# A three-block transformer kernel with an expm rotation: the MLP reordered by halves, the loads and the projections of the modulation put in order of need

**Profile.** How to read it: one execution, slowest core, us unless ns; L and a number is a source line. 1 busy time by engine, 2 the same in 40 slices (tenths; PEclk the granted TensorE clock), 3 DMA queues, 4 the chain that set the end, 5 groups by cost and what they waited for, 6 DMA issues and landing times.

```text
span 489.1 us, 12917 instructions
## 1 busy us (share of the span) xinstructions
PE 369.7 (76%) x5529; PEld 254.7 (52%) x5529; DVE 276.1 (56%) x922; ACT 117.6 (24%) x222; POOL 125.7 (26%) x234
## 2 busy tenths in 40 slices
PE   1485659794788898889489755875899479887786
PEld 1443337383677787779138323553376233455436
DVE  5435664348899975666842678766311534465421
ACT  1000000200120012222121048752223044553030
POOL 5321112012333332132323273012121231052103
PEclk9998665555585657779799885999899575889799
DMA  8800004729300000000000300000000000000001
GB/s 213 198 0 0 1 0 114 167 52 206 119 4 3 4 5 3 3 5 3 0 1 2 127 0 1 3 1 3 0 2 0 1 0 0 1 3 1 1 0 50
DMA packets 13272, 15.87 MB, mean 32 GB/s; under 512 B 5640, under 2 KB 11504, under 8 KB 12896
## 3 DMA queue, kind: packets, MB, share of 16 engines
q1 hardware_dynamic: 11932, 14.37, 11.8%
q10 hardware_dynamic: 1284, 0.68, 0.6%
HBM read 13.83 MB, written 1.22 MB: 31 GB/s over the span
## 4 chain that ended last, share of the span: by engine, by line
PE 56%; DVE 29%; issue 5%; DMA 4%; ACT 3%; POOL 2%; ACTq 0%; POOLq 0%; DVEq 0%
PE ps L737 6%; PE ps L419 5%; PE ps L551 5%; PE ps L783 5%; DMA x<-x_in_dram 4%; PE ps L557 3%; PE ps L639 3%; PE ps L321 3%; PE ps L315 3%; PE ps L330 2%; DVE probs L853 2%; PE ps L300 2%; PE ps L626 2%; PE ps L301 2%; DVE xn L989 2%
## 5 line engine op out<-in xcount | busy, mean ns | idle before, releaser
L1494 POOL TENSOR_TENSOR probs<-RD,dg 64x2 f32<-64x2 f32 x32 | 26.5, 829 | 150.2 <-DVE W L889 150.2
L1478 POOL TENSOR_TENSOR x<-x,delta 128x144 f32<-128x144 f32 x48 | 23.7, 494 | 117.3 <-DVE delta L1179 60.6
L315 PE MATMUL ps<-W,ident 64*64 64x66 f32 x128 | 19.5, 296 | 43.3 <-DVE W L889 41.1
L737 PE MATMUL ps<-xmT,w 128*128 128x512 f32 (+1 forms) x60 | 33.8, 701 | 17.2 <-DVE xmT L1022 17.2
L315 PEld LDWEIGHTS ps<-W,ident 64*64 64x64 f32 x128 | 14.4, 191 | 52.4 <-DVE W L889 45.2
L1547 POOL COPY vexp<-qkv 32x144 f32<-32x144 f32 x64 | 24.2, 378 | 47.7 <-ACT qkv L1352 44.0
L551 PE MATMUL ps<-wq,xmT 128*128 128x432 f32 x48 | 31.1, 781 | 6.1 <-issue 4.0
L851 DVE TENSOR_SCALAR probs<-ps 128x1 f32<-128x1 f32 (+1 forms) x32 | 5.0, 156 | 49.0 <-PE ps L330 47.6
L1393 ACT ACTIVATE probs<-probs 128x512 f32<-128x512 f32 (+1 forms) x24 | 13.5, 561 | 76.0 <-DVE probs L1111 76.0
L783 PEld LDWEIGHTS ps<-w,hT 128*128 128x128 f32 (+1 forms) x240 | 29.6, 190 | 2.3 <-issue 2.3
L783 PE MATMUL ps<-w,hT 128*128 128x144 f32 (+1 forms) x240 | 30.3, 287 | 0.0
(11 more groups left out here) (205 smaller groups left out, 807.1 us busy)
## 6 DMA issues: line engine op xcount, KB each, us to landing
gates<-gate_scratch SPq DMA_DIRECT2D x12, 288.0 KB, 6.3
w<-fc_w_dram SPq DMA_DIRECT2D x3, 576.0 KB, 5.6
hT<-ada_w_dram SPq DMA_DIRECT2D x3, 540.0 KB, 5.0
wq<-qkv_w_dram SPq DMA_DIRECT2D x3, 432.0 KB, 6.6
gates<-rot_w_dram SPq DMA_DIRECT2D x1, 1280.0 KB, 12.9
w<-fc_w_dram SPq DMA_DIRECT2D x3, 360.0 KB, 6.0
EF<-rot_w_dram SPq DMA_DIRECT2D x1, 640.0 KB, 14.9
EG<-rot_w_dram SPq DMA_DIRECT2D x1, 640.0 KB, 18.2
```

The lines of the kernel that those rows point to most:

```text
L315: mm = pe.matmul(ps[0:R, 7, ROW2 * i:ROW2 * i + R + 2], ident[0:R, k + i:k + i + 1].to_broadcast([R, R]), W[0:R, k:k + R + 2], start=True, ...
L737: pe.matmul(ps[0:rows, fc1_bank(h, m), :], w1[:, s, 0, m * P:m * P + rows], xmT[:, 0, HTOK * h:HTOK * (h + 1)], start=True, stop=False)
L1478: g.tensor_tensor(x[:, t, :], x[:, t, :], delta[:, t % 4, :], ALU.add).then_inc(done, 1)
L1494: link(g.tensor_tensor(isd[:, pair], RD[0:R, pair], dg[0:R, 2:3].to_broadcast([R, 2]), ALU.pow))
```

**Starting point.**

| | before |
|---|---|
| device time, median of 3 (us) | 491.81 (486.1 to 497.57) |
| profiled execution, its time (us) | 491.04 |
| its span (us) | 489.1 |
| PE busy | 369.7 us, 76% |
| DVE busy | 276.1 us, 56% |
| ACT busy | 117.6 us, 24% |
| POOL busy | 125.7 us, 26% |
| mean granted TensorE clock | 0.783 |
| chain that ended last | PE 56%, DVE 29%, issue 5%, DMA 4%, ACT 3%, POOL 2% |

**Reference program.**

```
def block(x, c, ...):                       # L0, L1, L3
    shift_msa, scale_msa, gate_msa, shift_mlp, scale_mlp, gate_mlp = split(silu(c) @ w_ada + b_ada, 6)
    x = x + gate_msa * attention(layernorm(x) * (1 + scale_msa) + shift_msa)   # 16 heads of 9
    h = gelu((layernorm(x) * (1 + scale_mlp) + shift_mlp) @ w1 + b1)           # 144 -> 576
    return x + gate_mlp * (h @ w2 + b2)                                       # 576 -> 144

def rotation(x, cond, P, W, b):             # L2
    U, _ = qr(P)                            # P is 144x64
    R = expm(A), A skew, its upper triangle silu(cond) @ W.T + b      # 64x64 for each sequence
    z = x @ U
    return x + (z @ R - z) @ U.T

x = block(x, L0); x = block(x, L1); x = rotation(x, L2); x = block(x, L3)
```

**Change tried.** The MLP goes by halves: `fc1` of the first half (its small group included), transposes of the second half, `fc2` of the first four tiles, `fc1` of the second half, `fc2` of the last four. The norm of the next block's first half stands between the gates of the two halves in the first block, and its transposes and modulation inside the last `fc2` tiles. PSUM banks are handed out anew for that, and the attention output of the last two blocks gets two banks in turn instead of one. x is loaded on SyncE's queue, right behind the first modulation weights, and the other early loads wait for the ones ahead of them; before, x was the last load of ScalarE's queue, beside all others. The chain does one step ahead of the first norm instead of three, so its last steps come two places later. The MLP's part of the first modulation is computed in the first block's attention. In the last block the remaining four qkv tiles go in two pairs. The modulation of the MLP's first half stands one step earlier in the last two blocks' attention. The clearing of `vexp` on GpSimd moves from the first block's MLP to the second block.

```diff
 REM = 32
-CH_START, CH_L1 = 3, 0
...
         ATT0 = T + 6
-        FC2_BANK = (2, 3)
-        FC1_ORDER = [(0, m) for m in range(MC - 1)] + [(0, MC - 1), (1, MC - 1)] + [(1, m) for m in range(MC - 1)]
+        FC2_BANK = (3, 6)
         QKV_FIRST = (T, T, HT)
-        QKV_BANK = [[3 + t % 4 if t < QKV_FIRST[n] else 7 for t in range(T)] for n in range(NB)]
-        O_BANK = (2, 3, 3)
...
         cf = [1.0 / factorial(i) for i in range(9)]
         EX0, EX1 = (3, 4), (5, 6)
         K_ACT = 3
 
         def fc1_bank(h, m):
-            return 3 + m if m < MC - 1 else 1 + h
+            return ((4, 5, 6, 0, 3), (4, 5, 0, 2, 1))[h][m]
 
         def x_updates(n):
 
...
             sp.dma_start(adaw[:, 0], ada_w[0]).then_inc(ld_ada[0], 16)
+            sp.dma_start(x[:], x_in.rearrange("(t p) f -> p t f", p=P)).then_inc(ld_x, 16)
+            sp.wait_ge(ld_ada[0], 16)
             sp.dma_start(wq[:, 0], qkv_w[0]).then_inc(ld_wq[0], 16)
-            sp.dma_start(adaw[:, 1], ada_w[1]).then_inc(ld_ada[1], 16)
+            sp.wait_ge(ld_x, 16)
             sp.dma_start(kmask[:], head_mask).then_inc(ld_const, 16)
             sp.dma_start(sgn[:], skew).then_inc(ld_const, 16)
             sp.dma_start(gb[:], qk_gb).then_inc(ld_const, 16)
             sp.dma_start(m01[:], pair_mask).then_inc(ld_const, 16)
+            sp.wait_ge(ld_wq[0], 16)
+            sp.dma_start(adaw[:, 1], ada_w[1]).then_inc(ld_ada[1], 16)
             sp.dma_start(rotw0, rot_w[:, :, 0:2048]).then_inc(ld_rot[0], 16)
             for kc in range(2):
                 sp.dma_start(rotw1[kc], rot_w[:, kc, 2048:4096]).then_inc(ld_rot[1], 16)
 
-            sp.wait_ge(ada_ps, 1)
+            sp.wait_ge(ada_ps, 2)
             sp.wait_ge(gseq_ps, 1)
             sp.wait_ge(pads_set, 1)
             sp.dma_start(adaw[:, 0], ada_w[2]).then_inc(ld_ada[2], 16)
...
 
-            def modulation(n):
+            def modulation(n, kinds=(0, 1, 3, 4)):
+
                 pe.wait_ge(ld_ada[n], 16)
-                if n >= 1:
-                    pe.wait_ge(ada_sb, n)
+                if n or 3 in kinds:
+                    pe.wait_ge(ada_sb, n + 1)
                 w = adaw[:, n % 2]
                 for i, kind in enumerate((0, 1, 3, 4)):
+                    if kind not in kinds:
+                        continue
                     chunked(ps[:, 6, i * SEQ:(i + 1) * SEQ], lambda kc, k: w[0:k, kc, kind * D:kind * D + P],
                             lambda kc, k: sT[0:k, kc, :], padded=False)
-                for i, kind in enumerate((3, 4)):
...
+                                           w[0:k, kc, kind * D + D - REM:kind * D + D], sT[0:k, kc, :],
...
                     pe.wait_ge(silu_done, 1)
-                    modulation(0)
+                    modulation(0, (0, 1))
                 if n == 2:
                     rotate()
-                ln_transpose(2 * n, 0)
+                if n != 1:
+                    ln_transpose(2 * n, 0)
                 pe.wait_ge(ld_wq[n], 16)
 
                 def qkv_main(t):
                     pe.wait_ge(mod_done, 4 * n + t // HT + 1)
-                    if t > QKV_FIRST[n]:
-                        pe.wait_ge(qkv_sb, T * n + t)
+                    if t > QKV_FIRST[n] + 1:
+                        pe.wait_ge(qkv_sb, T * n + t - 1)
                     elif 4 <= t < QKV_FIRST[n]:
                         pe.wait_ge(qkv_sb, T * n + t - 3)
                     elif n >= 1 and t < 4:
...
                     if t == 0:
-                        pe.wait_ge(qkv_sb, T * n + QKV_FIRST[n])
+                        pe.wait_ge(qkv_sb, T * (n + 1))
...
+                    if t >= 2:
+                        pe.wait_ge(gated1, T * n + t - 1)
                     for c in range(2):
-                        mm = pe.transpose(ps[0:C, O_BANK[n], c * P:(c + 1) * P], o[:, t % 2, c * C:(c + 1) * C], ident[:, :])
+                        mm = pe.transpose(ps[0:C, O_BANK[n][t % 2], c * P:(c + 1) * P], o[:, t % 2, c * C:(c + 1) * C], ident[:, :])
                     mm.then_inc(oT_ps, 1)
 
                 def project(t):
                     pe.wait_ge(oT_sb, T * n + t + 1)
                     if t == 0:
                         pe.wait_ge(ld_w[n], 16 * 3)
-                    chunked(ps[:, O_BANK[n], 0:D], lambda kc, k: oT[0:k, t % 2, kc, :],
+                    chunked(ps[:, O_BANK[n][t % 2], 0:D], lambda kc, k: oT[0:k, t % 2, kc, :],
                             lambda kc, k: wp[0:k, s, kc, :]).then_inc(pr_ps, 1)
...
                         gates_by_sequence(0)
+                        modulation(0, (3, 4))
...
                         scores(st)
-                    if QKV_FIRST[n] + st < T:
-                        project_qkv(QKV_FIRST[n] + st)
+                    if QKV_FIRST[n] + 2 * st < T:
+                        project_qkv(QKV_FIRST[n] + 2 * st, QKV_FIRST[n] + 2 * st + 1)
...
                     chain((CH_L1 + 1) // 2)
-                    if st == ATT - 2:
+                    if st == T + 1:
                         ln_transpose(2 * n + 1, 0)
...
 
-                def fc1():
-                    pe.wait_ge(mod_done, 4 * n + 3)
-                    if n == 0:
-                        pe.wait_ge(ex_act, 3 + SQUARINGS)
+                def fc1_quad(h, chained):
+
                     for m in range(MC - 1):
-                        fc1_main(0, m)
-                        if m < 2:
+                        fc1_main(h, m)
+                        if m < chained:
                             chain(1)
-                    ln_transpose(2 * n + 1, 1)
                     for m in range(MC - 1):
-                        fc1_rem(m, 0, m)
-                    pe.wait_ge(mod_done, 4 * n + 4)
-                    for h in range(2):
-                        fc1_main(h, MC - 1)
-                    for h in range(2):
-                        fc1_rem(h, h, MC - 1)
-                    chain(1)
-                    for m in range(MC - 1):
-                        pe.wait_ge(gelu_done, 2 * MC * n + m + 1)
-                        fc1_main(1, m)
-                        chain(1)
-                    for m in range(MC - 1):
-                        fc1_rem(m, 1, m)
+                        fc1_rem(m, h, m)
+
+                def fc1_last(h):
+                    fc1_main(h, MC - 1)
+                    fc1_rem(0, h, MC - 1)
 
                 def fc2(t):
-                    if t == 0:
-                        pe.wait_ge(gelu_done, 2 * MC * n + MC + 1)
-                    elif t == 1:
-                        pe.wait_ge(gelu_done, 2 * MC * n + MC + 2)
-                    elif t == HT:
-                        pe.wait_ge(gelu_done, 2 * MC * (n + 1))
+                    pe.wait_ge(gelu_done, 2 * MC * n + MC * (t // HT + 1))
                     if t >= 2:
                         pe.wait_ge(gated2, T * n + t - 1)
                     else:
@@ -785,9 +777,23 @@
                     mm.then_inc(m_ps, 1)
                     chain(1)
 
-                fc1()
-                for t in range(T):
+                pe.wait_ge(mod_done, 4 * n + 3)
+                if n == 0:
+                    pe.wait_ge(ex_act, 3 + SQUARINGS)
+                fc1_quad(0, 2)
+                pe.wait_ge(gated1, T * (n + 1))
+                fc1_last(0)
+                ln_transpose(2 * n + 1, 1)
+                chain(1)
+                for t in range(HT):
                     fc2(t)
+                pe.wait_ge(mod_done, 4 * n + 4)
+                fc1_quad(1, MC - 1)
+                fc1_last(1)
+                for t in range(HT, T):
+                    fc2(t)
+                    if n == 0 and t == HT + 1:
+                        ln_transpose(2, 0)
 
 
         @block.vector
...
-            def modulation(n):
-
-                v.wait_ge(ada_ps, n + 1)
+            def modulation(n, first=False):
+
+                v.wait_ge(ada_ps, n + 1 if first else n + 2)
                 src = ps[:, 6, 0:4 * SEQ].rearrange("p (k b) -> p k b", k=4)
                 rest = ps[:, 6, 4 * SEQ:6 * SEQ].rearrange("p (k b) -> p k b", k=2)
                 rem = ps[:, 6, 6 * SEQ:7 * SEQ].rearrange("p (k b) -> p k b", k=2)
-                if n == 0:
...
                             v.tensor_scalar(dst, part, not_ones, is_ones, ALU.mult, ALU.add)
                         else:
-                            v.tensor_scalar(dst, part, 1.0, not_ones, ALU.add, ALU.mult)
-                v.tensor_copy(mod[:, n, 0:4:2], src[:, 0:4:2])
-                v.tensor_scalar(mod[:, n, 1:4:2], src[:, 1:4:2], 1.0, None, ALU.add)
+                            v.tensor_scalar(dst, part, 1.0, not_ones, ALU.add, ALU.mult).then_inc(ada_sb, 1)
+                    return
+                k0 = 0 if n else 2
+                v.tensor_copy(mod[:, n, k0:4:2], src[:, k0:4:2])
+                v.tensor_scalar(mod[:, n, k0 + 1:4:2], src[:, k0 + 1:4:2], 1.0, None, ALU.add)
                 tables = [(mod_rest[:, n], rest)] if n == 0 else [(mod_rest[:, n], rest), (mod_rem[:, n], rem[:, :, 0:8])]
```

(95 more changed lines are left out.)

**After the run.** The edit cost 1.2% of the run time.

The changed kernel takes 492.98 us (median of 20 executions, 489.91 to 497.44); the kernel before takes 488.02 us (20 executions). The ratio is 1.012, with a 95% interval of 1.0092 to 1.0149: the change made it about 1.2% slower.

The account below looks back on a forecast made before the run. The kernel was taken as bound by one dependent path alternating between TensorE and VectorE. Terms of -10.7 + 9 - 5 - 5 - 4, about -16 us, gave 476 us, range 465 to 487.

Parts of the forecast that it names:

- the order of the MLP by halves: All three MLPs: qkv directly behind the first MLP, 5 us less; modulation waits gone in the other two, 5 us less.
- The start, 10.7 us: Before the first norm: earlier x load saves 4.9 us, two fewer factorisation steps 2.7 us each, moved modulation tables 0.7 us.
- the 0.7 us for the modulation tables: At the start: moving these tables out was to save 0.7 us.
- The two later factorisation steps: Steps not saved but slid back: 5 us charged in the first MLP, 2 us in the attention for longer, earlier steps.
- The moved half of the modulation: In the attention, where TensorE is busy: the modulation moved there was to cost 2 us.
- qkv at once behind the first MLP: After the first MLP: first half normed beside the last gates, so qkv follows second products at once, 5 us less.
- The second and third MLP: Modulation waits of 2.92 and 1.67 us go, uncovered gelu costs about 2 us: net 2.5 us less each.
- Two banks and pairs of qkv tiles: Two banks for the attention output and qkv tiles in pairs were to save some 4 us.
- strongest way to the other side: First MLP: TensorE waits at factorisation steps between gates and second products; with uncovered gelu in three blocks, ending near 493 us.

**Why the prediction was wrong.**

The prediction was 476 us, faster; the kernel took 492.98 us against 488.02 before. The main cause of its being slower: the change moved a memset on GpSimd (`vexp`, 4.36 us) to where it runs beside the second block's norm on VectorE. The four norm operations there took 4.98 us instead of 1.15, and TensorE waited 6.43 us. With only this memset put back the kernel took 487.69 us, 0.9972 of the kernel before (0.9927 to 1.0017): the loss is gone. The prediction put that move at nothing: it names it nowhere, and this is the first step that failed. The Trainium skill says on its page "SBUF — State Buffer", section "Who interferes with whom", that a VectorE `tensor_scalar` with both its ports in use and a GpSimd instruction can't run together, and that the second one waits until the first has finished. The trace agrees: the memset began first, 0.08 us ahead, one norm operation took 4,370 ns against a median of 340, and it ended 0.09 us after the memset.

That explains slower instead of the same. Why it isn't 12 us faster: the second step that failed is the order of the MLP by halves, booked with 10 us of gain (5 behind the first MLP, 5 in the other two). With the old order put back, the memset still beside the norm, the kernel took 491.75 us, 1.2 us less than the changed one: the new order gained nothing. Point by point:

- *The start, 10.7 us.* Right: the first qkv product came at 18.2 us instead of 28.9. Of that, the early load by itself gives 4.9 us (in the old kernel with the loads alone reordered the first qkv came at 24.0 us, and the lead was still 5.3 us at the third block, though the whole kernel took 485.85 us, 0.9969 of before, which is less than that lead), and the two steps fewer give 5.8, a little over their 5.4. One term was wrong: the 0.7 us for the modulation tables moved out of the start weren't there. The norm operation that moved up was held until another memset ended (1,181 ns for one operation), and the next operation began at 16.25 us with and without the tables.
- *The two later factorisation steps, charged with 5 us in the first MLP and 2 us in the attention.* Too small for the MLP. With three early steps again that stage took 34.4 us instead of 43.1, and 34.4 instead of 42.2 with the memset put back: the two steps cost 7.8 to 8.7 us there. The prediction's charge doesn't mention the clock: TensorE, which waits 3.34 us for one of them between second products, goes on at a granted clock of 0.50, 1.2 GHz, and a tile takes 2.77 us instead of 1.26. Against that stand 5.8 us that the move saves at the start, and in the attention 3.3 us saved in one pair of kernels (215.3 to 212.0 us) and 0.5 us lost in the other (212.7 to 213.2 us): the kernel took the same time with the two steps at either place, 492.98 and 493.22 us, or 487.69 and 487.58 us with the memset put back. So the prediction's net charge for moving them, 7 us against 5.4 gained at the start, was about right though its parts were not. What it left out in this stage is the order by halves: with three early steps the first MLP still took 34.4 us instead of 30.8, and of these 3.6 us about 1 is the next block's transposes, which now stand in it.
- *The moved half of the modulation, 2 us in the attention.* About right: computed at the start again it gave back 3.0 us of the attention (213.2 to 210.2 us) and cost the start nothing (first qkv product at 18.2 us with and without). The move bought nothing.
- *qkv at once behind the first MLP, 5 us less.* What failed here is that qkv's start ends the stage. The first two qkv tiles did follow at once, at 273.13 us, but the other six need the second half's norm, which needs the last gates. Up to the first q and k sum the stage took 15.9 us instead of 12.7, and 11.2 us with the memset put back: 1.5 us are gained, not 5. The 2 us ahead of the old first qkv that the prediction took as unfilled were VectorE's modulation of that half (271.58 to 273.39 us).
- *The second and third MLP, 2.5 us less each.* Wrong in sign: they took 28.2 and 29.1 us instead of 27.2 and 27.1. The wait of 1.67 us inside is gone. What came in its place was more than the gelu: 0.68 us for it, 0.40 us for a gate and about 1 us for the small group, which now goes half by half. Between the two second MLPs this order costs 1 us at a like clock: the first eight products took 5.40 us in both. In the third MLP another 1 us is the clock: the first eight products took 6.29 us instead of 5.25, at a granted clock of 0.63 over the first 7.2 us (before, 0.76 over the first 6.7). Where TensorE had 1.00 from the first product on, as with the memset put back or with three early steps, this order took 26.5 us; with both of these edits it took 28.2 and 29.0 us again. The other wait, 2.92 us ahead of the MLP, fell to 1.29 us in the second block, but moving the modulation one step up left TensorE waiting 2.44 us for the norm, so that wait didn't go either.
- *Two banks and pairs of qkv tiles, 4 us.* In the second attention, which has the banks and not the pairs, nothing (59.2 to 59.0 us). In the third 6.6 us (70.3 to 63.7); the kernels with this part took 63.5 to 66.2 us there, the two without it 70.3 and 73.2. A shorter third attention went with a longer third MLP: in all kernels with the new order the two together took 92.4 to 92.7 us, against 97.4 before, so the two stages gained 4.6 to 5.0 us, where up to 6.5 were forecast. Which part did it wasn't tried apart.

The forecast's strongest way to the other side gave nearly the measured time, 493 us, by steps between second products and uncovered gelu. Both were seen, and the first MLP did grow by 12.3 us, more than the 10.7 us that the start gained. But they are not what made the kernel slower: the steps' place left the total as it was, and the whole order of the MLPs put back took 1.2 us less. Without the memset's 5 us that way would have ended near the time before, so that its number came out is in part luck.

What stays open: the first attention with the three early steps took 215.3 us in one kernel and 212.7 in another that differ only in the memset behind it, so single stages, read from one execution of each kernel, are known to some 3 us. And whether the order by halves would lose or gain with the memset out of the way wasn't tried.

**What to carry to other kernels.**

When a diff moves work of an engine that isn't the bottleneck, look up what the other engines do at the new place: a memset that had stood beside a factorisation step, with one norm operation at its end held up (0.77 us of waiting), cost 5 us ahead of a norm that TensorE waited for. Work that is moved, not removed, has to be priced in the stage where it lands, the clock that a new wait leaves behind included. And when half of a stage starts earlier, ask which input of the other half comes last, for that one still sets the end.

**What the runs showed of the hardware.**

In the changed kernel a wait of 3.34 us of TensorE was followed by 9.4 us of nearly gapless work at a granted clock of 0.50.

A wide GpSimd memset held up a VectorE `tensor_scalar` of 128x144 that began while it ran, and each time that operation ended about 0.1 us after the memset: it took 4,370 ns beside the memset of 4.36 us, 1,298 ns at the end of the same memset in the kernel before, 1,181 and 552 ns at the end of the 1.80 us memset at the start; undisturbed it takes about 350. The three operations behind it took 168 to 340 ns or so, though memsets of 32x128 followed the large one on GpSimd. The factorisation's operations ran beside the large memset in 0.15 to 0.24 us, those of one to eight columns and, in the kernel before, some on 64x64 too. They differ from the held ones in width, in partitions, in the number of their inputs and in reading PSUM; which of these counts wasn't tried apart.
